# A scan layer: the products du*B divided anew among four engines, and loops of four chunks

## What was changed

`MOVED` gets a fifth step and `POOLED` a ninth, both at partly other places, which leaves 18 of 32 steps to VectorE's multiplications. Some pieces of TensorE's side work move by a step or change their place in the order. The ring indices of GpSimd's products take the chunk's parity into account, since nine is odd. The loops of every engine go over four chunks rather than two, with the chunks left over written out behind them.

```diff
-    HS, CONV, DU, YT = (19, 20, 25, 26), (2, 3, 5, 7), ((0, 1), (8, 9)), (17, 18, 4, 6)
+    HS, CONV, DU, YT = (19, 20, 25, 26), (2, 3, 5, 8), ((0, 1), (7, 9)), (17, 18, 4, 6)
...
-                                  (CONV[2], (5, 2)), (YT[3], (6, 1)), (CONV[3], (7, 2)), (DU[1][0], (9, 1)), (DU[1][1], (10, 1)),
+                                  (CONV[2], (5, 2)), (YT[3], (6, 1)), (DU[1][0], (7, 1)), (CONV[3], (7, 2)), (DU[1][1], (8, 1)),
...
-    POOLED = (2, 5, 10, 14, 16, 19, 23, 26)
-    MOVED = (7, 11, 17, 28)
-    SCALE_AT = {7: 4, 11: 8, 17: 14, 28: 25}
+    POOLED = (2, 5, 9, 13, 15, 18, 20, 23, 26)
+    MOVED = (7, 11, 17, 27, 30)
+    SCALE_AT = {7: 4, 11: 7, 17: 14, 27: 25, 30: 28}
...
-            with eng.Fori(0, (NC - 2) // 2) as i:
-                body(i * 2 + 1, 1, i, False, False)
-                body(i * 2 + 2, 0, i + 1, False, False)
+            with eng.Fori(0, (NC - 2) // 4) as i:
+                body(i * 4 + 1, 1, i * 2, False, False)
+                body(i * 4 + 2, 0, i * 2 + 1, False, False)
+                body(i * 4 + 3, 1, i * 2 + 1, False, False)
+                body(i * 4 + 4, 0, i * 2 + 2, False, False)
+            for c in range((NC - 2) // 4 * 4 + 1, NC - 1):
+                body(c, c % 2, c // 2, False, False)
...
+                r = (p * len(POOLED) + i) % BRING
...
-                sp.dma_start(b_sb[:, i % BRING, :], bc[p, n:n + 1, :].broadcast_to([P, T])).then_inc(s_b[i % BRING], 16)
+                sp.dma_start(b_sb[:, r, :], bc[p, n:n + 1, :].broadcast_to([P, T])).then_inc(s_b[r], 16)
...
-            with sp.Fori(0, (NC - 4) // 2) as i:
-                body(i * 2 + 1, 1, False, False, True)
-                body(i * 2 + 2, 0, False, False, True)
+            with sp.Fori(0, (NC - 4) // 4) as i:
+                for j in range(4):
+                    body(i * 4 + (j + 1), (j + 1) % 2, False, False, True)
...
-            def times_b(c, p, k):
-
-                i, q = pooled(0, k), k // NS
+            def times_b(c, p, half, k):
+
+                i, q = p * len(POOLED) + pooled(0, k), k // NS
                 pool.wait_ge(s_du, c * IB + (2 if q == 0 else 4))
-                pool.wait_ge(s_b[i % BRING], c * (16 * len(POOLED) // BRING) + (i // BRING + 1) * 16)
+                pool.wait_ge(s_b[i % BRING], half * (16 * len(POOLED)) + (i // BRING + 1) * 16)
```

More of the change, by code:

```diff
@@ L1405, in scan @@
                         dve.wait_ge(s_dx, c * (2 * len(POOLED)) + (i * 2 + j + 1))
-                        nc.vector.tensor_tensor_scan(h[:, k % 4, j, :], p_q[:, slot(p, k, j), :], bu[:, i % 2, j, :], carry[:, p, k, j:j + 1],
+                        nc.vector.tensor_tensor_scan(h[:, k % 4, j, :], p_q[:, slot(p, k, j), :], bu[:, (p * len(POOLED) + i) % 2, j, :], carry[:, p, k, j:j + 1],
                                                      ALU.mult, ALU.add).then_inc(s_scan, 1)
@@ L1474, in _ @@
                 if k < BU_AHEAD:
-                    times_b(0, 0, k)
+                    times_b(0, 0, 0, k)
             def body(c, p, half, first, last):
@@ L1480, in body @@
                     if k + BU_AHEAD in POOLED:
-                        times_b(c, p, k + BU_AHEAD)
+                        times_b(c, p, half, k + BU_AHEAD)
                     if k + BU_AHEAD - STEPS in POOLED and not last:
-                        times_b(c + 1, 1 - p, k + BU_AHEAD - STEPS)
+                        times_b(c + 1, 1 - p, half + p, k + BU_AHEAD - STEPS)
                     for i, at in enumerate(DT_STEPS):
```

## What the kernel has to compute

```python
dt = softplus(dt_r @ W_dt.T + b_dt)
A = -exp(A_log)
def step(state, inp):
    dt_t, B_t, C_t, u_t = inp
    dA = exp(dt_t[:, :, None] * A)
    state = dA * state + dt_t[:, :, None] * B_t[:, None, :] * u_t[:, :, None]
    y = einsum('bin,bn->bi', state, C_t)
    return (state, y)
y = ys.transpose(1, 0, 2) + hs * Dp
y = y * silu(gate)
return y @ W_out.T
```

## Baseline

| what | us |
|---|---|
| median of 3 runs (9121.99 to 9151.29) | 9124.59 |
| the profiled execution: own time | 9138.68 |
| the profiled execution: span | 9136.9 |
| PE busy in it (TensorE) | 8111.4 |
| DVE busy in it (VectorE) | 7277.9 |
| POOL busy in it (GpSimd) | 6586.2 |
| ACT busy in it (ScalarE) | 6100.1 |

### Its profile

How to read it: one execution, slowest core, us unless ns; L and a number is a source line. 1 busy time by engine, 2 the same in 40 slices (tenths; PEclk the granted TensorE clock), 3 DMA queues, 4 the chain that set the end, 5 groups by cost and what they waited for, 6 DMA issues and landing times. The chain is left out here.

```text
span 9136.9 us, 154193 instructions
## 1 busy us (share of the span) xinstructions
PE 8111.4 (89%) x42338; PEld 5678.4 (62%) x42338; DVE 7277.9 (80%) x8330; ACT 6100.1 (67%) x10979; POOL 6586.2 (72%) x3188
## 2 busy tenths in 40 slices
PE   9999999887888888888888888888888888888889
PEld 2775577554666566666666666666666666666678
DVE  7003400227999999999999999999999999999986
ACT  1222122337878888788888888878888888888763
POOL 0000000007999999999999999999999999999962
PEclk9999999998999999999999999999999999999999
DMA  0000000343444434434444443443444444444352
GB/s 27 10 18 28 5 14 11 116 132 96 125 123 123 122 122 127 122 123 123 123 128 123 122 124 121 127 123 121 124 125 125 122 122 121 125 126 123 122 172 80
DMA packets 592368, 951.81 MB, mean 104 GB/s; under 512 B 58371, under 2 KB 243687, under 8 KB 582359
## 3 DMA queue, kind: packets, MB, share of 16 engines
q1 hardware_dynamic: 582359, 875.27, 30.2%
q0 software_dynamic: 9216, 67.11, 3.8%
HBM read 778.58 MB, written 96.47 MB: 96 GB/s over the span
## 5 line engine op out<-in xcount | busy, mean ns | idle before, releaser
L1468 POOL TENSOR_TENSOR mm_hc<-mm_h,mm_c 128x1024 f32<-128x1024 f32 x2048 | 4831.7, 2382 | 276.3 <-DVE mm_h L1416 259.7
L1416 DVE TENSOR_TENSOR_SCAN mm_h<-mm_da,mm_carry,mm_p_q 128x512 f32<-128x512 f32 x3072 | 3750.6, 1270 | 0.0
L1118 PEld LDWEIGHTS mm_p_y<-mm_ident,mm_hc 128*128 128x128 f32 x16384 | 1979.2, 145 | 458.3 <-issue 343.3
L1118 PE MATMUL mm_p_y<-mm_ident,mm_hc 128*128 128x128 f32 x16384 | 2210.9, 280 | 3.9 <-POOL mm_hc L1468 3.9
L1282 ACT ACTIVATE mm_da<-mm_dt,mm_a 128x512 f32<-128x512 f32 x3072 | 2045.1, 716 | 12.6 <-DMA mm_dt<-mm_sp_e 7.1
L1394 DVE TENSOR_TENSOR mm_p_q<-mm_du,mm_p_q 128x512 f32<-128x512 f32 x2560 | 1634.1, 687 | 166.3 <-POOL mm_du L1452 100.2
L1406 DVE TENSOR_TENSOR_SCAN mm_h<-mm_p_q,mm_carry,mm_bu 128x512 f32<-128x512 f32 x1024 | 1250.6, 1267 | 0.0
L1459 POOL TENSOR_TENSOR mm_bu<-mm_du,mm_b 128x1024 f32<-128x1024 f32 x512 | 1210.6, 2364 | 11.7 <-DMA mm_b<-bc 9.6
L1078 PE MATMUL mm_p_w<-mm_hs,mm_taps 128*128 128x512 f32 x2048 | 1015.2, 620 | 107.9 <-ACT mm_du_t L1213 105.4
L234 PE MATMUL at_p_all<-at_v,at_probs 128*128 128x257 f32 x4096 | 931.3, 381 | 11.9 <-DVEq L305 11.9
L354 POOL COPY at_qnow<-at_qa 128x512 bf16 x16 | 9.7, 609 | 1256.1 <-PE at_p_all L220 658.6
(11 more groups left out here) (255 smaller groups left out, 10892.9 us busy)
## 6 DMA issues: line engine op xcount, KB each, us to landing
mm_c<-bc SPq DMA_DIRECT2D x2048, 256.0 KB, 3.3
mm_b<-bc SPq DMA_DIRECT2D x512, 256.0 KB, 3.5
mm_dt<-mm_sp_e POOLq DMA_DIRECT2D x64, 1024.0 KB, 8.6
mm_xn<-xn SPq DMA_DIRECT2D x65, 512.0 KB, 5.1
xn<-fc_xn SPq DMA_DIRECT2D x256, 128.0 KB, 2.1
mix<-mm_out SPq DMA_DIRECT2D x128, 256.0 KB, 3.5
co_xo<-mix SPq DMA_DIRECT2D x128, 256.0 KB, 2.9
at_xT<-in_xT SPq DMA_DIRECT2D x4, 2048.0 KB, 10.5
```

The costliest lines, as they stand in the source:

```text
L1118: mm = nc.tensor.matmul(y_block(tb, j), hc[:, k % HB, j, tb * P:(tb + 1) * P], ident_sb[:, :], is_transpose=True, start=False, stop=(k % N ...
L1416: nc.vector.tensor_tensor_scan(h[:, k % 4, j, :], da[:, k % 4, j, :], p_q[:, slot(p, k, j), :], carry[:, p, k, j:j + 1], ALU.mult, ALU.add ...
L1468: nc.gpsimd.tensor_tensor(hc[:, k % HB, :, :], h[:, k % 4, :, :], c_sb[:, k % CRING:k % CRING + 1, :].broadcast_to([P, 2, T]), ALU.mult).t ...
```

## Expected

GpSimd was to bound the kernel at 101.4 us a chunk against 103.4, a floor of 8,997 us; with 0.7 us of wait left, 64 x 1.3 = 83 us saved gave about 9,040 us, between 8,985 and 9,100.

## Measured

Slower: a run takes 0.55% more time than it did.

The changed kernel takes 9,183.98 us (median of 6 runs, 9,173.4 to 9,194.06), and the kernel before 9,133.33 us in the same comparison. The ratio is 1.0055, with a 95% interval from 1.0041 to 1.0069: about 50 us slower, where 83 us less were forecast.

The account below looks back on a forecast made before the run.

Parts of the forecast that it names:

- TensorE and ScalarE have over 10 us free per chunk, so neither should set the pace: TensorE swaps two spreads for eight transposes, ScalarE gets four more scalings; over 10 us free each per chunk absorbs this.
- GpSimd becomes the pace-setter, with a floor of 101.4 us a chunk: GpSimd's 99.0 us a chunk plus one product of 2.36 us; floor 2.0 us less a chunk, 8,997 us in all.
- The work taken from VectorE: Two of twenty states leave VectorE: four multiplications of 0.64 us, 2.6 us less a chunk, to 98.8 us.
- About 0.7 us of wait a chunk to remain: Wait expected between VectorE and GpSimd, almost equally loaded and joined by rings of two to four buffers: 0.7 us a chunk.
- The gain of the loops: Four-chunk loops halve the jumps back, where TensorE and ScalarE pause; perhaps 10 to 20 us, partly hidden behind GpSimd.
- The strongest way to the other side: Fifth moved product's scalings and transposes hold VectorE up about 3 us a chunk: about 9,190 us; chance of slower 0.08.

## Looking back

### Why the prediction was wrong

**The main cause.** The new division of the products is what made the kernel slower, and most of its loss is a stall of TensorE. In every chunk TensorE waited for ScalarE's copies of du (3.3 us in one piece, mean of 40 chunks), then ran the first convolution block mostly at 1.2 GHz (granted clock 0.57 in the mean; 3.5 us for four matmuls that take 1.98 us at full clock), and so delayed the addition of the last states to y, for which VectorE waited 1.63 us a chunk, against 0.60 before. With only these copies moved ahead of two waiting decays in ScalarE's order, the kernel took 9,096 us in place of 9,184, and VectorE's wait there was gone. The same move is worth only 20 us to the old division with loops of four (9,095 to 9,075). So of the 89 us by which the new division loses to the old one under the longer loops (9,184 against 9,095), about 68 us are this stall, and about 21 us remain without it. By the ratios, each to runs of the kernel before taken beside it, the loss is 0.87% or 79 us, and 57 us of it are the stall. The loops of four by themselves gained 0.32% or 29 us, and so about 50 us were seen in all.

**"TensorE and ScalarE have over 10 us free per chunk, so neither should set the pace."** This is the step that failed. The free time was there (3,503 of 4,000 us busy on TensorE, before and after). But it is a sum over a chunk, while each engine runs a fixed order: one copy that stood behind two waiting decays, and one convolution block ahead of the addition to y, were enough to hold VectorE up. The trace of before showed it already: a wait at the reading of y in 13 chunks of about 38.

**"GpSimd becomes the pace-setter, with a floor of 101.4 us a chunk."** Its work came out as forecast, 101.1 us a chunk, but it didn't set the pace of the chunk. With GpSimd's nine products cut to half, about 9.8 us a chunk, the kernel gained only 46 us, 0.7 us a chunk, and GpSimd sat idle for longer. It did hold VectorE up in one place: 1.05 us a chunk in step 18, whose product it makes behind two others in close order.

**The work taken from VectorE** was put at 2.6 us a chunk and measured 1.8 (101.4 to 99.6). The multiplications follow each other closer than their durations: behind the pair that starts at 5,040.59 us in the changed kernel the next scan starts at 5,041.79, so 0.60 us each, which gives 2.4 for four. The rest of the difference wasn't traced to instructions.

**"About 0.7 us of wait a chunk to remain"** was the term furthest off. It was meant for GpSimd, which was idle for 3.1 us of a chunk after the change (104.2 less 101.1). VectorE waited 2.0 us a chunk before and 4.6 after. By steps: the reading of y +1.03, GpSimd's product in step 18 +1.05, ScalarE's decays in step 9 +0.37, steps 27 and 28 around a moved product +0.79; the old wait of 0.84 for the spread in step 18 went. So 1.8 us of work less and 2.6 us of waits more make a chunk 0.7 us longer, about 47 us over 64 chunks.

**The gain of the loops**, put at 10 to 20 us, was right in direction and too low: with the old division kept, the loops of four gained 28 us. Under the new division they are worth more: with loops of two put back into the changed kernel it took 9,234 us, 50 us longer (64 by the ratios).

**The strongest way to the other side** named the fifth moved product, at 3 us of wait a chunk. The side came true, but this mechanism is not what brought it about. It is there at about a quarter of that size, and at another step: for the product moved in step 27, which the change scales two steps ahead (step 28 was scaled three ahead before), TensorE waits 1.8 us a chunk for ScalarE's scalings (before the change it had no such wait), and VectorE waits 0.8 us there and right behind. With the copies of du moved ahead, and so the stall gone, VectorE's wait there is 1.4 us, the largest part of the 2.3 us by which its waits then still exceed those under the old division.

**What stays open.** Before the change TensorE lost 3.1 us ahead of the spread of step 1 and only 1.5 us before the convolution block; after it, 0.2 and 3.3. Which of the moved places makes TensorE come to that spread without a pause (the moved product in step 30, the one in step 27, or the order of the pieces) wasn't tried. That the wait needs the low clock and not only the stall rests on the traces alone: of 40 chunks each, two after the change had a stall of 2.95 us at full clock and three before it one of 2.5 to 2.95 us, and VectorE waited in none of them; no run took the low clock away and left the stall. That the 21 us that remain without the stall are the waits at steps 27 and 28 wasn't tested by a run either.

### What to carry to other kernels

Free time per loop pass tells whether an engine can do its work, not whether it does it in time. When a change shifts an engine's idle time within the pass, look at the first thing that stands behind the new idle stretch in that engine's order, and at who waits for it. A copy that frees a shared PSUM bank should not stand behind an instruction that waits for something else; moving two such copies was worth about as much (76 to 88 us) as the whole change was forecast to bring (83 us).

### What the hardware showed

TensorE's clock fell behind the pause ahead of the convolution block in 38 of 40 chunks of the changed kernel, but not in each: in two chunks of the changed kernel's trace TensorE was idle for the same 2.95 us, and the four matmuls behind it took 3.17 us in one (at 5,034.65 us) and only 1.98 us in the other (at 6,705.38 us, at a granted clock of 1.00). The Trainium skill says in "TensorE: Matmul & The Clock Gate", section "What's actually happening", that "the default state is throttled, and activity releases the throttle". The trace agrees as far as it goes: in the first of these chunks the granted clock was 1.00 in the 3.6 us up to the end of the pause, and 0.60 in the 3.4 us behind it. So moving a pause that costs nothing in itself can be costly, by what then runs at half speed.
